# Padding of the expert slots written with the counts of 15 images, 512 rows per expert, ahead of the last image's scatter

**Trace summary.** The page is one execution under the profiler, slowest core; times in us unless marked ns, Lnnn a source line. Parts: engine busy times, 40 slices in busy tenths (PEclk is TensorE's granted clock), DMA queues, the critical chain, the costliest instruction groups (busy, mean ns, idle before and its releaser), DMA issues.

```text
span 422.0 us, 9473 instructions
## 1 busy us (share of the span) xinstructions
PE 358.1 (85%) x2624; PEld 259.2 (61%) x2624; DVE 288.8 (68%) x1075; ACT 260.8 (62%) x662; POOL 214.5 (51%) x316
## 2 busy tenths in 40 slices
PE   2787798999999999998787877169999999999685
PEld 2354455666656566655444544048999898888585
DVE  3458598899999999999989267505555555555213
ACT  2365478988889989887766543035565565565303
POOL 2133125366666766666655454304666666666700
PEclk9999899999999999999989699869999999999969
DMA  8525576474656575433740000442223333311188
GB/s 273 135 77 140 133 216 158 110 198 108 166 160 193 140 184 138 110 102 94 200 102 29 26 21 28 133 113 78 84 83 104 90 99 87 97 58 48 50 296 305
DMA packets 43481, 52.38 MB, mean 124 GB/s; under 512 B 8339, under 2 KB 36019, under 8 KB 43283
## 3 DMA queue, kind: packets, MB, share of 16 engines
q1 hardware_dynamic: 38470, 41.08, 35.4%
q0 software_dynamic: 4544, 9.38, 6.7%
q10 hardware_dynamic: 416, 1.33, 1.1%
HBM read 33.80 MB, written 19.76 MB: 127 GB/s over the span
## 4 chain that ended last, share of the span: by engine, by line
ACT 27%; PE 22%; DVE 19%; issue 13%; DMA 7%; POOL 3%; ACTq 2%; SPq 2%; DVEq 2%; POOLq 0%
ACT prob L631 6%; DVE gT_both L1229 6%; ACT rest L840 4%; DVE yb L1237 3%; ACT ys L849 3%; PE PV L1296 3%; DMA prob<-res 3%; PE EX L1284 2%; DVE mneg L999 2%; ACT xT L833 2%; PE W L1316 2%; ACT tn L652 2%; PE MX L1274 2%; ACT parts L680 2%; PE W L1341 2%
## 5 line engine op out<-in xcount | busy, mean ns | idle before, releaser
L999 DVE TENSOR_REDUCE mneg<-MX 128x2 f32<-128x512 f32 x128 | 83.6, 675 | 6.2 <-PE MX L1274 5.9
L631 ACT ACTIVATE prob<-EX 128x512 f32<-128x512 f32 x128 | 71.0, 598 | 9.5 <-PE EX L1284 9.5
L539 POOL DMA_INDIRECT slots<-rows,dest x64 | 63.3, 989 | 23.6 <-issue 16.5
L1274 PE MATMUL MX<-kst,qst 96*128 96x256 bf16 x256 | 49.7, 277 | 5.5 <-DVE mneg L999 4.3
L1284 PE MATMUL EX<-qst,kst 99*128 99x256 bf16 x256 | 47.6, 282 | 7.5 <-ACT prob L631 6.5
L1614 PE MATMUL W<-w2s,gT_both 128*128 x312 | 42.7, 280 | 3.1 <-DVE gT_both L1229 1.6
L1614 PEld LDWEIGHTS W<-w2s,gT_both 128*128 128x128 f32 x312 | 38.7, 191 | 9.5 <-issue 7.9
L617 POOL DMA_INDIRECT res<-ys,xt_more x36 | 35.4, 984 | 16.8 <-ACT ys L849 11.3
L1604 PE MATMUL EX<-xT,Ae_both 128*128 128x256 f32 x156 | 41.0, 386 | 0.0
L1221 DVE COPY Ae_both<-A 128x512 f32 x39 | 16.7, 429 | 32.4 <-PE PV L1604 19.6
L1284 PEld LDWEIGHTS EX<-qst,kst 99*128 99x128 bf16 x256 | 21.0, 100 | 28.1 <-ACT prob L631 21.2
(11 more groups left out here) (219 smaller groups left out, 804.4 us busy)
## 6 DMA issues: line engine op xcount, KB each, us to landing
qk_parts<-parts SPq DMA_DIRECT2D x16, 384.0 KB, 3.0
qst<-qk_parts SPq DMA_DIRECT2D x16, 192.0 KB
kst<-qk_parts SPq DMA_DIRECT2D x16, 192.0 KB
xt_more<-slots SPq DMA_DIRECT2D x18, 130.0 KB, 2.1
qst<-qk_parts SPq DMA_DIRECT2D x16, 128.0 KB
kst<-qk_parts SPq DMA_DIRECT2D x16, 128.0 KB
X<-res SPq DMA_DIRECT2D x4, 512.0 KB, 7.5
prob<-res SPq DMA_DIRECT2D x4, 512.0 KB, 8.5
```

The costliest lines, as they stand in the source:

```text
L539: pool.indirect_dma_start(out=slots, out_offset=bass.IndirectOffsetOnAxis(ap=dest[q][:, n, k:k + 1], axis=0), in_=rows[b % ROW_RING][:, n, ...
L631: act.activation(prob[:, h, :, :], EX[h % 2][:], ACT.Exp, scale=SCALE).then_inc(s["ex_ok"], 1)
L999: dve.tensor_reduce(mneg[p][:, 2 * pair:2 * pair + 2, k], MX[c % 2][:], AX.X, ALU.max, negate=True).then_inc(s["mx_ok"], 1)
L1274: mm = pe.matmul(MX[c % 2][:, u, :], stack(qst, b, h, k * P, P), stack(kst, b, h), start=True, stop=True)
```

**Timings so far.**

| | before |
|---|---|
| time, median of 3 runs | 422.52 us |
| profiled execution: own time, span | 423.88 us, 422.0 us |
| PE busy | 358.1 us (85%) |
| DVE busy | 288.8 us (68%) |
| ACT busy | 260.8 us (62%) |
| POOL busy | 214.5 us (51%) |
| `slots` scatters on POOL (L539) | 64, mean 989 ns |
| pad DMAs on SP and on ACT (L377) | 4 and 4, 130.0 KB each |

**Computes.**

```python
x = x + conv_block(_gn(x))                     # per image, linear in the tokens
t = _to_tokens(x)                              # 16 x 256 tokens, C = 128
t = t + attention(_ln_t(t))                    # 8 heads of 16
t = t + moe(_ln_t(t))
# moe, E = 8 experts, K = 2:
probs = softmax(xf @ router_w + router_b)
topk_p, topk_i = jax.lax.top_k(probs, K)
gates  = zeros((T, E)).at[arange(T)[:, None], topk_i].set(topk_p)
h      = einsum('td,edh->teh', xf, w1) + b1
gated  = silu(einsum('teh,ehf->tef', h, wg) + bg) * (einsum('teh,ehf->tef', h, wv) + bv)
y      = einsum('tef,efd->ted', gated, w2) + b2
out    = einsum('ted,te->td', y, gates)
```

**Modification.** The padding is 512 rows to an expert and begins at the count of the first 15 images, `seen`, which step B + 4 of VectorE and step B + 5 of TensorE work out. SyncE issues the DMAs of five experts at the end of its steps, ScalarE those of three within its step B + 5. GpSimd waits, at the start of its step B + 6, for all of the padding, and scatters the last image's rows over it. The final count is still worked out for the table. `cnt_i` is gone, and so is the semaphore of the warm-up activation. The result's buffer has more room for padding.

```diff
-PADS = E + SPARE
+SENT = 4
+PADS = 2 * E + SPARE
+SP_PADS = 5
 ...
-        cnt_i = sb("cnt_i", [P, E], I32)
+        seen = sb("seen", [P, E], BF16)
+        seen_i = sb("seen_i", [P, E], I32)
 ...
         def pad_slots(eng, experts, pad_ok):
-            eng.wait_ge(s["cnt_ok"], 1)
+            eng.wait_ge(s["seen_ok"], 1)
             for e in experts:
-                n_e = eng.value_load(cnt_i[0:1, e:e + 1], min_val=0, max_val=TOK)
-                eng.dma_start(slots[bass.ds(n_e + e * SLOTS, PAIR), :], pad[e]).then_inc(s[pad_ok], 16)
+                n_e = eng.value_load(seen_i[0:1, e:e + 1], min_val=0, max_val=TOK - N)
+                eng.dma_start(slots[bass.ds(n_e + e * SLOTS, 2 * PAIR), :],
+                              pad[2 * e:2 * e + 2].rearrange("a r c -> (a r) c")).then_inc(s[pad_ok], 16)
 ...
@@ block.sync
             steps(sp, step, B + 5, 0)
-            pad_slots(sp, range(E // 2), "pad_st")
+            pad_slots(sp, range(SP_PADS), "pad_st")
             sp.wait_ge(s["vk_mm"], B)
-            sp.wait_ge(s["pad_st"], 16 * (E // 2 + 1))
-            sp.wait_ge(s["pad2_st"], 16 * (E // 2))
+            sp.wait_ge(s["pad_st"], 16 * (SP_PADS + 1))
+            sp.wait_ge(s["pad2_st"], 16 * (E - SP_PADS))
 ...
@@ block.gpsimd, step
+                if t == B + 6:
+                    pool.wait_ge(s["pad_st"], 16 * (SP_PADS + 1))
+                    pool.wait_ge(s["pad2_st"], 16 * (E - SP_PADS))
                 if live(t - 7) and t != B + 4:
                     scatter_rows(t - 7, o, 0)
 ...
@@ block.scalar
                 if t == B + 5:
+                    pad_slots(act, range(SP_PADS, E), "pad2_st")
                     folded(5, 6)
 ...
             steps(act, step, B + 6)
-            pad_slots(act, range(E // 2, E), "pad2_st")
             folded(7)
 ...
@@ block.vector
                 if t == B + 5:
                     send_to_slots(t - 7, o)
+                    dve.wait_ge(s["seen_mm"], 1)
+                    dve.tensor_copy(seen_i[:], W[0][:, 0:E]).then_inc(s["seen_ok"], 1)
                     bias_rows(1)
 ...
+                if t == B + 4:
+                    done(dve, s["route"], B - 1, ROUTE, -SENT)
+                    dve.tensor_tensor(seen[:], cum[0][:, 1], mask[0][:, 1], ALU.add).then_inc(s["seen_end"], 1)
 ...
             tab(dve.tensor_copy(cnt[:], W[0][:, 0:E]))
-            dve.tensor_copy(cnt_i[:], cnt[:]).then_inc(s["cnt_ok"], 1)
 ...
@@ block.tensor
                 if t == B + 5:
                     ranks(t - 7, o)
+                    pe.wait_ge(s["seen_end"], 1)
+                    pe.wait_ge(s["t2_ok"], B)
+                    pe.matmul(W[0][:, 0:E], ones[:], seen[:], start=True, stop=True).then_inc(s["seen_mm"], 1)
 ...
             pe.wait_ge(s["cend_ok"], 1)
-            pe.wait_ge(s["t2_ok"], B)
+            pe.wait_ge(s["seen_ok"], 1)
             pe.matmul(W[0][:, 0:E], ones[:], cend[:], start=True, stop=True).then_inc(s["cnt_mm"], 1)
```

More of the change, by code:

```diff
@@ L356, in hybrid_block @@
                for t in (qst, kst)]
-        names = """awo_ld one_ld x_ld0 x_ld1 x_ld2 x_ld3 warm_ok f_ld c_ld z_pool z_dve g_bn g_ag g_sq g_m2 g_mm g_all g_sqm g_var
+        names = """awo_ld one_ld x_ld0 x_ld1 x_ld2 x_ld3 f_ld c_ld z_pool z_dve g_bn g_ag g_sq g_m2 g_mm g_all g_sqm g_var
             g_eps g_rstd g_shift idb_ok xn_ok xs_ok kv_mm kv_ok q_mm q_ok vk_mm vk_ok out_mm x1_ok
@@ L365, in hybrid_block @@
             fold_mm A_ok fbias_mm brow_ok browT_mm bias_ok route lexp_ok rank_mm copy_ok tag_ok gate_ok
-            row_st0 row_st1 row_st2 row_st3 cend_ok cnt_mm cnt_ok tab tab_ok pad_st pad2_st slot_ld0 slot_ld1
+            row_st0 row_st1 row_st2 row_st3 cend_ok seen_end seen_mm seen_ok cnt_mm tab tab_ok pad_st pad2_st slot_ld0 slot_ld1
             slot_ld2 slot_ld3 slot_ld4 slot_ld5 slot_ld6 slot_ld7 slot_ld8 slot_ld9 slot_ld10 slot_ld11 xT_mm xT_ok Ae_ok gate_mm val_mm sg_ok gT_ok
@@ L464, in step @@
                     sp.dma_start(slots[E * SLOTS:, :].rearrange("(a r) c -> a (r c)", a=P),
-                                 pad[E:PADS].rearrange("t p c -> (t p) c").rearrange("(a r) c -> a (r c)", a=P)
+                                 pad[2 * E:PADS].rearrange("t p c -> (t p) c").rearrange("(a r) c -> a (r c)", a=P)
                                  ).then_inc(s["pad_st"], 16)
@@ L625, in _ @@
             act.wait_ge(s["z_pool"], 1)
-            act.activation(warm[:], neg_half[:, 0:1], ACT.Exp).then_inc(s["warm_ok"], 1)
+            act.activation(warm[:], neg_half[:, 0:1], ACT.Exp)
             def head_exp(b, h):
```

**Outcome.** The kernel now needs 0.62% more time.

| | before | after |
|---|---|---|
| time, median of 12 runs each | 422.57 us | 425.55 us |
| ratio to before, 95% interval | 1 | 1.0062 (1.0031 to 1.0093) |
| profiled execution: own time, span | 423.88 us, 422.0 us | 422.81 us, 421.0 us |

The account below looks back on a forecast made before the run. Bound by the chain from count through padding to first tile loads; early padding, then the scatters and their landing, start SyncE 3.1 us later: 422.5 + 3.1, about 425.6 us, range 423.0 to 428.2.

Parts of the forecast that it names:

- What was bound: Final count to first tile loads: last padding DMA lands at 273.38 us, only then SyncE loads; last scatter ends earlier, 269.46.
- The early count: Count after image 14's places (258.25 us): ready 0.2 later, at 258.5; SyncE's five DMAs leave between 259.5 and about 265.4.
- The landing of the padding: Padding doubled to 2.13 MB: 8.8 us with all engines busy, about 1.6 of start and landing, in at about 269.9.
- The scatters behind it: GpSimd's four scatters of the last image, held until the padding lands: 4.85 us, now ending at 274.8.
- Their landing: After the last image's four scatters end: rows land 1.5 to 2 us later, at about 276.5.
- The sum: SyncE's tile loads start 3.1 us later, the expert phase just shifts: 422.5 + 3.1, about 425.6 us.
- the term for the first load: SyncE's start on the tile loads: at about 276.5 us instead of 273.4, 3.1 us later.
- The way to the other side: Doubled padding moves faster, lands at 266.5; scatters end 271.4, land 273.0; kernel 422.1 us; no chance of its own given.

**Why the prediction was right.**

The change traded a padding of 8 us behind the last image's places for a longer padding, begun ahead of them, and a scatter behind that padding. The main cause of the 0.6% is this series: padding, four scatters, landing, first load. With the last image's rows sent to another buffer, so that their scatter waited for no padding, the kernel took 422.48 us, a ratio to the kernel before of 0.9952, 1.1% below the changed kernel's 1.0062. Within the series the early start (6.31 us) and the scatters that now stand behind it (4.87 us and 1.31 us of landing) cancel, and the doubled bytes (2.30 us) are most of what remains. With 512 rows in the old order alone the kernel before went to a ratio of 1.0049; with 384 rows in the new order the ratio was 1.0017.

- What was bound. The prediction said that the padding was the last thing before the tile loads and that the scatter was done before it. That held, and the kernel whose last rows went to another buffer puts a number on it: with its scatter waiting for no padding, the first load is issued 7.99 us after the last places instead of 10.42. So about 2.4 us is what a better place for the padding alone could have brought. By the timed ratio of 0.9952 it is 2.0 us.
- The early count. The count of the first 15 images was forecast 0.25 us after image 14's places; it took 0.07 (254.25 to 254.32), and five issues of SyncE took 5.87 us against 5.9 forecast.
- The landing of the padding. 8.8 us of data and 1.6 of start and landing were forecast, 10.4 from the first issue; GpSimd went on after 10.28 us, and after 10.65 in a second trace of the same kernel. The sum came out by luck, as its two parts were off in opposite directions. The bytes moved in 7.5 us, from 256.5 to 264.0, and the rest, 1.2 us ahead of them and 1.6 until GpSimd's next scatter, took 2.8. The rate had been read from ScalarE's queue before, 0.53 MB in 35 engine-us, 0.24 MB/us with 16 engines; the same queue in the changed kernel moved 0.80 MB in 12.8% of 16 engines in 20 us, 41 engine-us, which is 0.31. (The Trainium skill, page "DMA: Bandwidth & Descriptors", section "Anatomy of one DMA — SWDGE (gpsimd) path", fits about 2.0 us as the fixed part of a DMA issued by GpSimd, with the receipt of the write as most of it. The 2.8 us here, for eight DMAs of SyncE and ScalarE and with GpSimd's restart in it, are above that.) The DMA view of the changed kernel from 255 to 275 us, 40 slices of 0.5 us, shows the stretch, and so does its windows view (length, busy time and count for PE, PEld, DVE, ACT, POOL, granted clock, DMA share, GB/s): from 256.5 to 264.0 us the engines are busy for 0.94 of the time at 317 GB/s, 2.38 MB, of which up to 0.27 are image 14's scatters.

```profile
DMA  0009966999398699960000004030040040000180
GB/s 16 0 0 399 266 266 266 300 233 233 108 466 341 275 449 441 449 266 33 0 0 0 0 0 133 0 125 8 0 133 0 0 133 0 0 0 0 25 218 23
q10 hardware_dynamic: 96, 0.80, 12.8%
...
256.50:264.00 7.50, 4.66 (x13) 1.72 (x12) 5.88 (x27) 1.76 (x3) 2.74 (x3) 1.00 0.94 317
```

- That bytes set it, and not the issues of SyncE, is borne out by moving one of SyncE's five DMAs to ScalarE: the scatters started 11.31 us after the first issue, no earlier than with five and three (10.28, and 10.65 in the second trace). The same page of the Trainium skill, "DMA: Bandwidth & Descriptors", section "Issuing engines are not separate DMA queues", says that DMAs of all issuing engines run on the same 16 engines and that more issuers only save time at the sequencers; these runs agree, as the more even split gained nothing. It is not a pure proportion: with 384 rows instead of 512, three quarters of the bytes, the scatters started 1.0 us earlier, not 2.2.
- The scatters behind it. 4.85 us were forecast and 4.87 came. Their landing was put at 1.5 to 2 us and took 1.31: this term was too large. The same landing took 1.31 in the kernel whose last rows went to another buffer (270.44 to 271.75) and 1.32 in a second trace of the changed one. From there to the first tile load SyncE took 1.13 us, 0.38 more than before; the prediction had no term for this difference.
- The sum. 3.1 us was forecast for the first load, 2.55 came from the last places (10.42 to 12.97) and 2.6 from image 14's (16.00 to 18.62). The rest of the kernel simply shifted, as forecast; 0.4 us were added there in these two executions, and the traces of all the kernels run here vary by more (147.75 to 148.72 us from the first load to the end). That the median lies 0.05 us from the forecast is luck as well: the term for the first load was 0.5 us too large, and the interval of the ratio is 1.3 us wide to either side.
- The way to the other side, a padding that lands so early that the scatters cost nothing, did not happen: it needed the padding to land 7.0 us after its first issue, and GpSimd went on only after 10.28.

What stays open: why the scatters started 0.7 to 1.0 us later with four padding DMAs each on SyncE and ScalarE than with five and three, which is one trace against two. With the padding doubled in the kernel before, the first load came 3.4 us later in the traces and the ratio gives 2.1 us; the rest is not accounted for. And it is open whether a drop of TensorE's clock ahead of the last places makes the change cheaper, as the first load of the kernel before hangs on those places and that of the changed one on image 14's. In the changed kernel's second trace, with such a drop, the first load came 18.85 us after image 14's places, against 18.62 without one, so the drop hardly touches it; but the ratio on that chip was 1.0093, not smaller.

**What to carry to other kernels.**

Work that is started early to take it off the end of a chain must be asked what now waits for it. Here it was written under the rows of a later scatter, so the scatter, until then hidden beside it, moved to the end of the chain and gave back nearly the whole head start, 6.18 of 6.31 us; and an early start without the final count had to be paid for in bytes. Before moving the last finisher, look at the second to last: with the scatter waiting for no padding the first load was issued 2.4 us earlier than before the change, and moving the padding had no more than that to give.

**What the runs showed of the hardware.**

TensorE's granted clock drops for 3.4 or 6.8 us at places that differ from one execution to the next, so a time since the start of the span is a poor anchor. The places of image 14 came at 258.25 us in the kernel before, and at 255.44 in the one with 512 rows of padding in the old order, whose stages are the same up to there; in two traces of the changed kernel they came at 254.25 and 257.00. How much of these differences the clock makes is not shown. From there to the last image's places it took 5.6 to 5.7 us in the three traces in which no drop fell between them, and 7.2 to 7.3 in the five in which one of 3.4 us did. All eight traces have another drop earlier, between 227 and 241 us. It lasts 6.8 us in those three and 3.4 in the other five: in the kernel before the clock was 0.50 from 234.0 to 240.7 us, and TensorE was busy all that time. In the kernel with 384 rows, five padding DMAs on SyncE and three on ScalarE, eight matmuls of the stage that multiplies weights together took 5.18 us instead of 3.60, with a granted clock of 0.54 over the window, so for most of it at 1.2 of 2.4 GHz. TensorE was busy all through that window and for about half of the 3 us before it. Its PE timeline, a window of the kernel before, and two windows of the one with 384 rows (columns as above):

```profile
257.45 5.18 PE L1397 MATMUL MX<-X,yb 128*128 128x512 f32 x8
```

```profile
234.00:240.70 6.70, 6.70 (x20) 4.01 (x21) 0.71 (x4) 2.12 (x7) 4.55 (x5) 0.50 0.12 40
```

```profile
254.00:257.00 3.00, 1.49 (x12) 1.17 (x13) 2.76 (x16) 1.04 (x5) 0.10 (x1) 1.00 0.02 5
257.00:260.00 3.00, 3.00 (x7) 1.45 (x7) 2.48 (x15) 0.00 (x0) 2.39 (x3) 0.54 0.49 154
```

In the changed kernel TensorE also idles for 12.9 us ahead of its first tile, from 262.1 us. The granted clock is still 1.00 until 266 us and is 0.50 from 270 on, and the first four matmuls of 256 columns take 1.91 us; in the kernel before, after 10.4 us of idling, they take 1.91 us too (at 279.10), so this costs both alike.
